# Row sums inverted on four partition groups, x plus bias summed in memory: a transformer layer on eight cores

**Profile.** The page is one execution under the profiler, slowest core; times in us unless marked ns, Lnnn a source line. Parts: engine busy times, 40 slices in busy tenths (PEclk is TensorE's granted clock), DMA queues, the critical chain, the costliest instruction groups (busy, mean ns, idle before and its releaser), DMA issues.

```text
span 6440.7 us, 86016 instructions; the slowest of 8 cores (6401.4 to 6440.7 us)
## 1 busy us (share of the span) xinstructions
PE 5983.6 (93%) x27879; PEld 2751.5 (43%) x28444; DVE 3809.5 (59%) x3186; ACT 3606.6 (56%) x3702; POOL 508.3 (8%) x952
## 2 busy tenths in 40 slices
PE   8999999998999999999999997785899999999998
PEld 3444444443444444454455542332344444444443
DVE  0003777676777776788888888982343434444444
ACT  1324777776777776788788877761333322343322
POOL 1111000000000000110011000000000000000000
PEclk9999999999999999999999999998999999999999
DMA  9977545437455544676577637248644497664543
GB/s 161 179 144 145 114 102 115 101 87 136 105 110 109 101 98 97 126 153 133 104 141 149 138 75 160 61 120 192 200 148 157 151 158 233 216 229 150 174 159 137
DMA packets 290430, 896.96 MB, mean 139 GB/s; under 512 B 57552, under 2 KB 130256, under 8 KB 245968
## 3 DMA queue, kind: packets, MB, share of 16 engines
q0 software_dynamic: 136512, 641.79, 43.7%
q1 hardware_dynamic: 153488, 249.63, 14.8%
HBM read 959.48 MB, written 124.78 MB: 168 GB/s over the span
## 4 chain that ended last, share of the span: by engine, by line
PE 76%; DVE 6%; DMA 5%; issue 5%; SPq 3%; ACT 3%; POOL 0%; DVEq 0%; ACTq 0%; another core or an unknown queue 0%; POOLq 0%
PE pd L608 19%; PE pd L470 15%; PE pd L479 12%; PE pd L551 11%; PE pd L529 11%; PE pd L626 6%; DVE acc L920 4%; SPq L1221 3%; ACT exs L708 2%; DVE rl L880 1%; DMA wv<-wvt 1%; PE pd L517 1%; DMA ybscr<-r 1%; DMA gam<-w1t 1%; ACT vsb L662 1%
## 5 line engine op out<-in xcount | busy, mean ns | idle before, releaser
L920 DVE TENSOR_TENSOR acc<-acc,exs 128x1024 f32<-128x1024 f32 x2016 | 2469.1, 1225 | 840.0 <-ACT exs L708 764.5
L708 ACT ACTIVATE exs<-pd,negc 128x1024 bf16<-128x1024 f32 x2048 | 2262.8, 1113 | 930.2 <-PE pd L551 839.9
L551 PE MATMUL pd<-qr,kq 128*128 128x512 bf16 x4026 | 1214.8, 382 | 65.7 <-ACT exs L708 60.8
L529 PE MATMUL pd<-exs,vq 128*128 128x512 bf16 x3963 | 1202.6, 383 | 63.2 <-DVE osb L926 50.6
L608 PE MATMUL pd<-ybf,wqb 128*128 128x512 bf16 x5519 | 1209.9, 379 | 6.9 <-DVE r L894 0.9
L479 PE MATMUL pd<-wv,xg 128*128 128x512 bf16 (+1 forms) x5051 | 1045.3, 340 | 122.2 <-ACT vsb L662 57.7
L470 PE MATMUL pd<-xg,wk 128*128 128x512 bf16 x4012 | 1020.8, 381 | 46.7 <-DMA xg<-xb 17.1
L750 ACT ACTIVATE wqb<-wst,thr 128x2048 bf16<-128x2048 f32 x264 | 527.5, 1999 | 792.0 <-PE pd L626 338.8
L608 PEld LDWEIGHTS pd<-ybf,wqb 128*128 128x128 bf16 x5632 | 550.9, 98 | 665.7 <-issue 1.7
L956 DVE SCALAR_TENSOR_TENSOR wqb<-wst,thr,wqb 128x2048 bf16<-128x2048 f32 x264 | 612.4, 2347 | 373.8 <-ACT wqb L750 373.8
L479 PEld LDWEIGHTS pd<-wv,xg 128*128 128x128 bf16 x5120 | 497.8, 99 | 620.7 <-issue 185.0
(11 more groups left out here) (88 smaller groups left out, 2217.4 us busy)
## 6 DMA issues: line engine op xcount, KB each, us to landing
xg<-xb POOLq DMA_DIRECT2D x320, 512.0 KB, 13.8
wst<-w1t POOLq DMA_DIRECT2D x88, 1024.0 KB, 6.4
wst<-w2t POOLq DMA_DIRECT2D x88, 1024.0 KB, 7.1
wst<-w3t POOLq DMA_DIRECT2D x88, 1024.0 KB, 6.6
gam<-w1t POOLq DMA_DIRECT2D x88, 512.0 KB, 5.0
gam<-w2t POOLq DMA_DIRECT2D x88, 512.0 KB, 5.3
gam<-w3t POOLq DMA_DIRECT2D x88, 512.0 KB, 7.0
kq<-kscr SPq DMA_DIRECT2D x72, 512.0 KB, 6.9
```

Of the source, the lines that this page charges most:

```text
L529: mm = e.matmul(po[:, q2 * 512:(q2 + 1) * 512], v[:, kc % 16 * 128:(kc % 16 + 1) * 128], exs[t % NEX][:, q2 * 512:(q2 + 1) * 512], start=( ...
L551: mm = e.matmul(ps[t % 2][:, q2 * 512:(q2 + 1) * 512], kt[:, kc % 16 * 128:(kc % 16 + 1) * 128], qr[h % NQR][:, qp * 1024 + q2 * 512:qp * ...
L708: e.activation(exs[t % NEX][:], ps[t % 2][:], AF.Exp, bias=negc[:, h:h + 1]).then_inc(a_exp, 1)
L920: e.tensor_tensor(a[:], a[:], exs[t % NEX][:], ALU.add).then_inc(d_acc, 1)
```

**Old kernel.**

| | before |
|---|---|
| time, median of 3 runs (lowest to highest) | 7146.29 us (6443.54 to 7435.44) |
| profiled execution: its time, and its span on the slowest core | 6442.2 us, 6440.7 us |
| spans of the eight cores | 6401.4 to 6440.7 us |
| granted TensorE clock, mean of a core | 0.980 to 0.983 |
| TensorE matmuls (PE) busy | 5983.6 us (93%) |
| VectorE (DVE) busy | 3809.5 us (59%) |
| ScalarE (ACT) busy | 3606.6 us (56%) |
| GpSimd (POOL) busy | 508.3 us (8%) |
| DMA | 896.96 MB, mean 139 GB/s |

**Reference program.**

```python
def attn(x, w_qkv, b_qkv, w_proj, b_proj):
    q, k, v = jnp.split(x @ w_qkv + b_qkv, 3, axis=-1)      # 16 heads of 128
    attn = softmax(einsum('bqhd,bkhd->bhqk', q * SCALE, k), axis=-1)
    return einsum('bhqk,bkhd->bqhd', attn, v).reshape(b, l, d) @ w_proj + b_proj

def bitlinear(x, w):
    gamma = jnp.mean(jnp.abs(w))
    return x @ jnp.clip(jnp.round(w / (gamma + 1e-8)), -1, 1).T

x = layernorm(x + attn(x, ...))
x = layernorm(x + bitlinear(sigmoid(bitlinear(x, w1)) * bitlinear(x, w2), w3))
```

**Change tried.** Six things are done together. (1) x plus bias is built in DRAM (xps) during the second group of heads: sixteen copies of the bias on SyncE's queue, then sixteen accumulating DMAs, DRAM to DRAM, on GpSimd's queue; r1 is then loaded from xps in one DMA. (2) A unit's row sums are made by four fp32 matmuls of 256 columns, each with 32 columns of ones, into four groups of 32 partitions of one bank; one reciprocal of 128x256 inverts all (into rr); four selecting matmuls (sel holds one row of ones in each group), two steps apart, spread a quarter each over the partitions (jobs "B"), and the multiplication reads PSUM. (3) ScalarE copies all of po. (4) The transposing loads of the first half go to ScalarE's queue, after row tiles 6 and 10; those of the second half are spread over the three first column blocks of the third matrix. (5) In the rest of the projection scale1 of a tile comes right after its statistics. (6) The last unit's spreads stand between the first projection jobs after attention.

```diff
-            due.append((64 * (u + 1) + 5, ("L", u, 0)))
-            due.append((64 * (u + 1) + 13, ("L", u, 1)))
+            due.append((64 * (u + 1) + 4, ("L", u, 0)))
+            for i in range(4):
+                due.append((64 * (u + 1) + 11 + 2 * i, ("B", u, i)))
...
+    xps = nc.dram_tensor("xps", [16, 128, D], F32, kind="Internal").ap()
...
-                def lsum(u, half):
-                    b = aux_free(("L", u, half))
+                def lsum(u):
+
+                    b = aux_free(("L", u, 0))
                     e.wait_ge(d_acc, 64 * (u + 1))
-                    e.matmul(b, ones_f[:, 0:128], acc[u % 2][:, half * 512:(half + 1) * 512],
-                             start=True, stop=True).then_inc(s_L, 1)
+                    for j in range(4):
+                        mm = e.matmul(b[32 * j:32 * j + 32, 0:256], ones_f[:, 0:32],
+                                      acc[u % 2][:, j * 256:(j + 1) * 256],
+                                      start=True, stop=True, tile_position=(0, 32 * j))
+                    mm.then_inc(s_L, 1)
+
+                def spread(u, i):
+
+                    b = aux_free(("B", u, i))
+                    e.wait_ge(d_ev, P.free[("L", u, 0)][1])
+                    e.matmul(b[:, 0:256], sel[32 * i:32 * i + 32, 0:128], rr[32 * i:32 * i + 32, 0:256],
+                             start=True, stop=True, tile_position=(32 * i, 0)).then_inc(s_B, 1)
...
-                        e.activation(osb[:, 0:512], po[:, 0:512], AF.Identity,
+                        e.activation(osb[:], po[:], AF.Identity,
                                      bias=zero1[:, 0:1]).then_inc(a_po, 1)
...
                     norm1(tb)
+                    if tb in (6, 10):
+                        q = (tb - 6) // 4
+                        for y in range(4 * q, 4 * q + 4):
+                            e.wait_ge(m_yc[y % NR], rows(y))
+                        for dc in range(NCK):
+                            e.dma_start(out=ybf[:, dc * 1024 + q * 512:dc * 1024 + (q + 1) * 512],
+                                        in_=ybscr[q * 512:(q + 1) * 512, dc * 128:(dc + 1) * 128],
+                                        transpose=True).then_inc(m_yb, 16)
...
+                e.memset(sel[:], 0.0).then_inc(d_cx, 1)
                 e.memset(mask4[:], 0.0).then_inc(d_cx, 1)
-                e.wait_ge(d_cx, 1)
+                e.wait_ge(d_cx, 2)
                 for j in range(4):
+                    e.memset(sel[32 * j:32 * j + 1, 0:128], 1.0)
...
-                        _, u, half = item
-                        cs = slice(half * 512, (half + 1) * 512)
-                        e.wait_ge(s_L, P.lcount[item])
-                        e.reciprocal(rl[:], b).then_inc(d_ev, 1)
-                        e.wait_ge(d_ev, P.free[item][1])
-                        if half == 0:
-                            e.wait_ge(a_po, u + 1)
-                        e.tensor_tensor(osb[:, cs], osb[:, cs], rl[:], ALU.mult).then_inc(d_on, 1)
+                        _, u, i = item
+                        if kind == "L":
+                            e.wait_ge(s_L, u + 1)
+                            e.reciprocal(rr[:], b[:, 0:256]).then_inc(d_ev, 1)
+                        else:
+                            cs = slice(i * 256, (i + 1) * 256)
+                            e.wait_ge(s_B, 4 * u + i + 1)
+                            if i == 0:
+                                e.wait_ge(a_po, u + 1)
+                            e.tensor_tensor(osb[:, cs], osb[:, cs], b[:, 0:256], ALU.mult).then_inc(d_on, 1)
...
-                def unload(u):
-                    e.wait_ge(s_PV, 64 * (u + 1))
-                    if u >= 1:
-                        e.wait_ge(a_on, u)
-                    e.tensor_copy(osb[:, 512:1024], po[:, 512:1024]).then_inc(d_po, 1)
...
-                    if db == 1:
-                        scale1(tb - 1)
+                    if jn < 4 * NA + 4:
+                        finish(("B", NU - 1, jn - 4 * NA))
+                    if jn == 4 * NA + 3:
+                        scale1(NA - 1)
+                    if db == 3:
+                        scale1(tb)
...
+                    if T == 20:
+                        e.wait_ge(m_bp, 16 * 16)
+                        for tb in range(16):
+                            e.dma_start(out=xps[tb], in_=xr[tb], accum_op=ALU.add,
+                                        max_dma_last_dim=8192).then_inc(m_xp, 16)
...
-                def x_add(tb):
-                    b = tb % NR
-                    e.wait_ge(m_bp[b], rows(tb))
-                    e.dma_start(out=r1[b][:], in_=xr[tb], accum_op=ALU.add).then_inc(m_rx[b], 16)
...
+                    if tb == 0:
+                        e.wait_ge(m_xp, 16 * 16)
+                    e.dma_start(out=r1[b][:], in_=xps[tb]).then_inc(m_rx[b], 16)
...
-                def yb_load(qt):
-
-                    for tb in range(qt * 4, qt * 4 + 4):
-                        e.wait_ge(m_yc[tb % NR], rows(tb))
-                    e.wait_ge(s_PV, NT)
-                    if qt >= 2:
+                def yb_load(c0, c1):
+
+                    if c0 == 0:
+                        for b in range(NR):
+                            e.wait_ge(m_yc[b], rows(max(y for y in range(16) if y % NR == b)))
                         e.wait_ge(s_x2, JCK)
-                    for dc in range(NCK):
-                        c = dc * 1024 + qt % 2 * 512
-                        e.dma_start(out=ybf[:, c:c + 512],
-                                    in_=ybscr[qt * 512:(qt + 1) * 512, dc * 128:(dc + 1) * 128],
+                    for c in range(c0, c1):
+                        dc, q = c // 2, c % 2
+                        e.dma_start(out=ybf[:, dc * 1024 + q * 512:dc * 1024 + (q + 1) * 512],
+                                    in_=ybscr[1024 + q * 512:1024 + (q + 1) * 512, dc * 128:(dc + 1) * 128],
                                     transpose=True).then_inc(m_yb, 16)
...
+                for tb in range(16):
+                    e.dma_start(out=xps[tb], in_=bpr[:, :]).then_inc(m_bp, 16)
...
-                e.wait_ge(s_x2, JCK)
-                yb_load(2)
-                yb_load(3)
                 for db in range(4):
                     for tb in range(8):
                         r2_store(tb, db)
                     if db < 3:
                         for tb in range(8):
                             r2_load(tb, db + 1)
+                        yb_load(11 * db, min(32, 11 * db + 11))
```

More of the change, by code:

```diff
@@ L142, in __init__ @@
                 if jp >= len(jobs):
-                    goal2 = min(16 * len(pjobs), 16 * len(pjobs) * (t - 1935) // 109)
+                    goal2 = min(16 * len(pjobs), 16 * len(pjobs) * (t - 1939) // 105)
                     if pp >= len(pjobs) or pdone >= goal2:
@@ L168, in __init__ @@
         assert jp == len(jobs) and dp == len(due) and pp == len(pjobs), (jp, dp, pp)
-        self.start += [("L", NU - 1, 0), ("L", NU - 1, 1)]
-        self.end[("L", NU - 1, 0)] = NT
-        self.end[("L", NU - 1, 1)] = NT
+        for x in [("L", NU - 1, 0)] + [("B", NU - 1, i) for i in range(4)]:
+            self.start.append(x)
+            self.end[x] = NT
         self.aux = {x: k for k, x in enumerate(self.start)}
@@ L184, in __init__ @@
                     self.free[x] = ("a", na)
+                elif x[0] == "B":
+                    self.free[x] = ("o", 4 * x[1] + x[2] + 1)
                 elif x[0] == "J":
@@ L289, in build @@
     osb = at("osb", 1024, F32, K + 84 * kb)
-    rl = at("rl", 512, F32, K + 88 * kb)
+    rr = at("rr", 256, F32, K + 88 * kb)
+    sel = at("sel", 128, F32, K + 89 * kb)
     obf = [at(f"obf{i}", 1024, BF16, K + 90 * kb + 2 * kb * i) for i in range(2)]
@@ L326, in build @@
         bank = [dd[i // 2][:, i % 2 * 512:(i % 2 + 1) * 512] for i in range(8)]
-        s_fill, s_S, s_PV, s_L, s_G = (sem(n) for n in ("s_fill", "s_S", "s_PV", "s_L", "s_G"))
+        s_fill, s_S, s_PV, s_L, s_B, s_G = (sem(n) for n in ("s_fill", "s_S", "s_PV", "s_L", "s_B", "s_G"))
         s_J, s_x1, s_x2, s_w, s_tb = (sem(n) for n in ("s_J", "s_x1", "s_x2", "s_w", "s_tb"))
@@ L333, in build @@
             sem(n) for n in ("a_exp", "a_ev", "a_po", "a_gm", "a_on", "a_rt", "a_y", "a_sgn", "a_sg", "a_rt2", "a_o"))
-        d_set, d_acc, d_ev, d_po, d_sq, d_cx, d_cs, d_gs, d_on = (
-            sem(n) for n in ("d_set", "d_acc", "d_ev", "d_po", "d_sq", "d_cx", "d_cs", "d_gs", "d_on"))
+        d_set, d_acc, d_ev, d_sq, d_cx, d_cs, d_gs, d_on = (
+            sem(n) for n in ("d_set", "d_acc", "d_ev", "d_sq", "d_cx", "d_cs", "d_gs", "d_on"))
         d_jv, d_bn, d_ag, d_rs, d_nm, d_q, d_h, d_r2, d_bn2, d_ag2, d_rs2, d_nm2, d_o = (
@@ L352, in build @@
         m_o = [sem(f"m_o{i}") for i in range(2)]
-        m_bp = [sem(f"m_bp{i}") for i in range(NR)]
+        m_bp, m_xp = sem("m_bp"), sem("m_xp")
         m_rx = [sem(f"m_rx{i}") for i in range(NR)]
@@ L413, in build @@
         for u in range(NU - 1):
-            on_at[P.end[("L", u, 1)] + 4] = u
```

(73 more changed lines are left out.)

**Estimate beforehand.** TensorE was taken to bound the attention stage, and VectorE to be the limit late in attention. The terms -20 -25 -50 -13 +50 = -58 us took the profiled 6442 us to 6385 us, range 6290 to 6475 us.

**Effect.** The kernel now needs 4.4% more time.

The kernel became slower: the ratio of its time to that of before is 1.0438, with a 95% interval of 1.0365 to 1.0512. The profiled execution took 6722.98 us, with a span of 6721.4 us, where before it was 6440.7 us. (Executions in which the cores of a die run at a lower clock are left out of every comparison here; the medians of all, 7093.76 us after and 6807.74 us before, hold some of them.)

What follows compares the result with a forecast made beforehand.

Steps and rivals of the forecast that it cites:

- late attention: Late in attention, with no projection left to fill in, VectorE is the limit; six us a unit over four units saves 25 us.
- the output projection: In the output projection, one load for two, earlier scale and transposes off SyncE's queue return 50 us of TensorE's 86.6 us wait.
- the summing in memory: Second group of heads: sixteen accumulations on GpSimd's queue take up to 146 us, its loads arrive late; a standstill of 50 us.
- the row sums: In attention, dropping VectorE's output copy and inverting fewer columns cuts TensorE's waits; 20 us of 86 us kept as gain.
- the wait for r2s: Spreading the second transposes removes about 13 us of the wait for r2s.
- The strongest way to the other side: Accumulations at half rate, 18 us each, TensorE stands some 240 us, pairs of spreads stall the fill: about 6580 us.

**Why the prediction was wrong.**

It gave 6385 us, within 6290 to 6475 us; the kernel took 6723 us and was slower by 4.4%. Of the five terms of the sum two came out (late attention, the output projection) and three were wrong (the summing in memory, the row sums, the wait for r2s).

**The main cause: two bursts of DMA.** The summing of x and bias in memory was priced at a standstill of 50 us; issued in two bursts it cost 226 us more than spread out. With the same sixteen copies and sixteen accumulations issued one at a time, behind the stores of keys and values and behind the x loads, and everything else alike, the kernel took 6436 us instead of 6661 us (both with plain loads in place of the transposing ones): 249 us came back at the beginning of attention, and the spread transfers cost some 21 us later. The price was set from accumulating loads into SBUF, 9.1 us each, so up to 146 us for sixteen, of which 50 us were taken as standstill. Three things in that step failed. First, only the accumulations were counted: the sixteen bias copies before them made a stand of their own (101 us in the trace, 108 us when they alone were spread), though they are on another queue than the loads that came late. Second, the sixteen accumulations between two places in memory needed 181 us from the first issue to the last landing, some 11 us each. Third, nothing measured stood behind the step from 146 us of transfers to 50 us of standing; nearly all of it stood, 145 us. The loads that had to come in time were the tiles of w1 whose absolute sums ScalarE takes during attention, one every 15 us or so from two buffers. ScalarE works in the order of the program, so one late tile held up all exponentials, 101 us and 145 us long, and with them TensorE.

**The row sums in the filled units.** The prediction kept a gain of 20 us, by setting 86 us of measured waits against an unpriced list of costs. The waits that it named did fall (those for VectorE's copy and for the reciprocal, from 86 to 28 us over the run), and yet the 24 filled units became 75 us longer. With the old row sums put back, and both bursts spread, the kernel took 6350 us instead of 6436 us: the new row sums cost 86 us. What failed is the step that named the holds of the auxiliary banks, five a unit in place of two, and gave them no price. Fill jobs (the pieces of the next heads' keys, queries and values) and spreads (the matmuls that hand the inverted sums to all partitions) share two banks in strict turn, and a spread can only stand between two jobs; 27 pairs of spreads formed in these units, and the second of each pair had to wait, 0.4 to 1.6 us and 30 us in all, for the bank of the job that had just ended; single spreads did not wait. Halving the holds (two spreads into one bank, from the bf16 form) made the kernel 98 us faster (6418 to 6320 us), while making the matmuls shorter, by bf16, in the same four holds made it only 17 us faster (6436 to 6418 us). Of the 77 us that halving gave in the filled units, 40 us were waits, 8 us the spreads themselves, and at most 22 us a higher granted clock (0.991 in place of 0.983); the rest is open, and so is what the other steps and the fewer products in that run did. The matmuls were miscounted too: a unit has eight fp32 matmuls in place of two, six more and not four, and in the filled units they kept TensorE busy for 81 us in place of 49 us. The forecast gain was not out of reach: with two holds the kernel took 6320 us, 30 us less than with the old row sums.

**Late attention** was forecast at -25 us, since VectorE sets the pace there and gets back six us a unit. It was -26.2 us over four units (27 to 30), and with the old row sums put back (both bursts spread) these units took 24 us longer. The mechanism and the size were right (the inverted columns, though, fell to a quarter, 1,024 to 256 a unit, and not to half, as the prediction says beside the right times). The last unit, which the sum does not have, became 8.9 us longer, and it was 9 us shorter again with the old row sums.

**The output projection** was forecast at -50 us, by one load in place of two. From the last score to the first matmul of the feed-forward it was -51.5 us, with TensorE's wait for r down from 86.6 to 36.6 us. VectorE's wait for the load into r, 102.5 us before, fell to 1.3 us, so the loads were what held the sums, as the prediction says; how much the earlier scale gave was not tried. That the size came out is in part luck: the prediction names the transposes on ScalarE's queue and gives them no price, and the issue of their two sets of sixteen held that queue for 37.9 and 28.7 us, while VectorE once waited 30.8 us for ScalarE. With plain loads in place of the transposes this stage took another 30 us less.

**The wait for r2s** (the tiles to which VectorE adds the output of the third matrix) was to lose 13 us by spreading the second transposes. It did not: 19.1 us before, 20.5 us after, and the stretch from the end of the first two matrices to the end of the kernel grew by 9.9 us. With plain loads in place of the transposes this stretch was 25 us shorter, so the transposes still cost time where they now stand; which of them was not tried.

The strongest way to the other side was given as accumulations at half the rate, 18 us each, with some 240 us of standing, and pairs of spreads that stall the fill: 6580 us, with a chance of 0.06. The pairs came. The 240 us came by luck: the two stands were 246 us, but the accumulations took 11 us each and made 145 us of them; the other 101 us came from the bias copies, which the prediction does not count. The 6580 us also leave the row sums near their forecast, which they missed by some 95 us in the filled units.

**What to carry to other kernels.**

A one-time piece of memory work belongs between the periodic loads, one transfer at a time: in one go it delayed here the small, regular load that an in-order engine waited for next, on its own queue and on another. To price it, look for the load with the least slack (here two buffers, one tile every 15 us), not only for the total of bytes. Before a result is cut into more pieces, count how often the pieces take a buffer that is shared in turn; here such a hold between two long jobs cost a wait for the neighbour's bank, and shortening its own work only made that wait longer.

**What the runs showed of the hardware that was not expected.**

An accumulating DMA of 1 MB between two places in memory, issued by itself among the other traffic, landed after 24.3 to 49.8 us (median 27.6 us); into SBUF the same accumulation had taken 9.1 us in the kernel before. Sixteen in a row landed within 181 us, some 11 us for each.

After two pairs of pauses of TensorE (1.31 and 0.38 us in each), 11 us apart, the granted clock was 0.62 over the next 4.5 us of unbroken work, after 1.00 behind the first pair. With half the holds the mean granted clock of 24 units was 0.991 in place of 0.983.

A load on one queue was slowed fivefold by a burst on another: two gam tiles issued between 580 and 600 us, which had landed in a median of 23.6 us in the kernel before, took 123.6 us while SyncE's queue copied 16 MB. With the copies spread, ScalarE's stand for them was gone.

The issue of sixteen transposing loads held ScalarE's queue for 37.9 us, and for 28.7 us the second time; with plain loads in their place it was 25.1 and 13.9 us.
